# Three of eight routing heads summed by GpSimd, another threshold search, and new orders

### Which function is being tuned?

```python
# attention: 16 heads of 8, context of 64 rows
Q, K, V = split_heads(layernorm(x) @ W_Q.T + b_Q), split_heads(ctx @ W_K.T + b_K), split_heads(ctx @ W_V.T + b_V)
x = x + softmax(Q @ K^T / sqrt(8)) @ V @ W_O.T + b_O
# experts: 8 routing heads, 2 x 32 keys each, 1024 experts
xn = rms(layernorm(x)) * norm_w
sim = einsum('bthpd,hkpd->pbthk', (xn @ wq).reshape(B, T, 8, 2, 128), keys)
# per head: the 16 best of the 32 x 32 sums sim[0][i] + sim[1][j]
final_scores, experts = top16(sim[0][i] + sim[1][j])
hidden = gelu(xn @ expert_down[experts]) * relu(final_scores)
x = x + sum over heads and their 16 experts of hidden * expert_up[expert]
```

### What was edited?

In every tile, heads 5, 6 and 7 leave the path through `pair`, `find_below` and `lower`. GpSimd writes their 32 x 32 sums to SBUF (`outer`), and VectorE masks them in place (`mask`). Head 5's result is where `add_kept` adds heads 0 to 2; ScalarE keeps heads 3 and 4, and GpSimd adds those two. Each half of a tile's output is gathered from four buffers. The threshold search has a first maximum over 21 sums (`find_first`), then zeroes what isn't below its last and takes a second maximum of 87 (`find_rest`). The variance's shift and scale move from GpSimd to VectorE, the rounding of `spread` from ScalarE to GpSimd; the context is loaded with the key and value weights, and the loads are dealt to the two queues otherwise. Gelu is computed by halves. The orders of all engines, the PSUM banks and the idle matmuls are others.

```diff
+PAIRED = [5, 5, 5, 5]
+OUTER = [[5, 6, 7], [5, 6, 7], [5, 6, 7], [5, 6, 7]]
+ALONE = [[3], [3], [3], [3]]
+MORE = [[4], [4], [4], [4]]
+SUMMED = [[0, 1, 2], [2, 1, 0], [2, 0, 1], [2, 0, 1]]
+GATHERS = [4, 4, 4, 4]
...
+    ("kv", 0): 3, ("probs", 1, 0): 2, ("q", 1): 1, ("scores", 1, 0): 3, ("y", 1): 2,
...
+            def gather(t, s, h):
...
+                if h == TOTAL:
+                    was_read("lowered", t, SUMMED[t][-1])
+                    src = kept_dve(t)
+                else:
+                    src = homes[t, h]
+                    if h in OUTER[t]:
+                        pe.wait_ge(masked[t, h], 1)
...
             sp.dma_start(x_in[:, 0:BATCH_TILES, :], x_v[0]).then_inc(x_loaded[0], 16)
-            sp.dma_start(for_kv[:], for_kv_in).then_inc(for_kv_loaded, 16)
-            sp.dma_start(ctxT[:], ctxT_in).then_inc(ctx_loaded, 16)
...
+            sp.dma_start(for_q[:], for_q_in).then_inc(for_q_loaded, 16)
...
+                act.dma_start(for_kv[:], for_kv_in).then_inc(for_kv_loaded, 16)
+                act.dma_start(x_in[:, BATCH_TILES:, :], x_v[1]).then_inc(x_loaded[1], 16)
...
+            def round_spread():
+                pool.wait_ge(spread_loaded, 16)
+                nc.gpsimd.tensor_copy(spread[:], spread_f[:]).then_inc(spread_ready, 1)
...
+            def pair_few(t, q):
+
+                hs = slice(RH // 2 * q, RH // 2 * (q + 1))
+                pool.wait_ge(lists_sorted[q][t], 1)
+                add_rects(few[:, t, hs, :], FEW, t, hs).then_inc(few_ready[q][t], 1)
...
+            def outer(t, h):
+
+                pool.wait_ge(sims_ready[t], 1)
+                shape = [P, NK, NK]
+                nc.gpsimd.tensor_tensor(homes[t, h].rearrange("p (i j) -> p i j", i=NK),
+                                        sims[:, t, h, 0, :].unsqueeze(2).to_broadcast(shape),
+                                        sims[:, t, h, 1, :].unsqueeze(1).to_broadcast(shape),
+                                        ALU.add).then_inc(outer_ready[t, h], 1)
...
+            root_in(0); set_up(); add_bias(3); root_in(1); add_bias(0); add_bias(2); add_bias(1); round_spread()
+            root_attended(1); outer(1, 6); pair_few(1, 1); split(1); outer(1, 7); pair_few(1, 0); root_attended(0)
+            root_attended(3); pair_cands(1, 0); pair_cands(1, 1); outer(1, 5); pair_few(0, 1); split(3)
+            pair_few(0, 0); pair_few(3, 1); root_attended(2); pair_cands(0, 0); split(0); pair_cands(0, 1)
+            outer(0, 5); add_more(1, 4); split(2); pair_few(3, 0); outer(0, 7); pair_cands(3, 1); pair_cands(3, 0)
+            pair_few(2, 0); pair_cands(2, 0); outer(3, 5); add_more(0, 4); pair_few(2, 1); pair_cands(2, 1)
+            outer(2, 5); outer(0, 6); outer(3, 6); outer(3, 7); add_more(3, 4); outer(2, 6); add_more(2, 4)
+            outer(2, 7)
...
+            def find_first(t, q):
+
+                dve.wait_ge(few_ready[q][t], 1)
+                for h in range(RH // 2 * q, RH // 2 * (q + 1)):
+                    reached[t, h] = step(nc.vector.max(best[:, t, h, :], few[:, t, h, :]))
...
+                for h in heads:
+                    dve.wait_ge(dve_step, reached[t, h])
+                    reached[t, h] = step(nc.vector.scalar_tensor_tensor(cands_rest[:, h, :], cands[:, t, h, :],
+                                                                        best[:, t, h, MAX8 - 1:MAX8],
+                                                                        cands[:, t, h, :], ALU.is_lt, ALU.mult))
                 for h in heads:
                     dve.wait_ge(dve_step, reached[t, h])
...
+                    k = step(nc.vector.max(next_best[:, t, h, :], cands_rest[:, h, :]))
+                dve.wait_ge(dve_step, k)
+                nc.vector.scalar_tensor_tensor(cut[:, t, hs], top_sim[:, t, hs], -MARGIN, next_best[:, t, hs, MAX8 - 1],
+                                               ALU.mult, ALU.add).then_inc(cut_ready[q][t], 1)
+
+            def mask(t, h):
+
+                dve.wait_ge(outer_ready[t, h], 1)
+                dve.wait_ge(cut_ready[h // HALF_CHUNKS][t], 1)
+                pairs = homes[t, h]
+                nc.vector.scalar_tensor_tensor(pairs, pairs, next_best[:, t, h, MAX8 - 1:MAX8], pairs,
+                                               ALU.is_ge, ALU.mult).then_inc(masked[t, h], 1)
```

More of the change, by code:

```diff
@@ L35 @@
 MARGIN = float(2 ** -20)
+FEW = [(0, 1, 0, 8), (1, 3, 0, 4), (4, 4, 0, 1)]
+FEWER = sum(ni * nj for _, ni, _, nj in FEW)
+assert all(any(i0 <= i < i0 + ni and j0 <= j < j0 + nj for i0, ni, j0, nj in FEW)
+           for i in range(MAX8) for j in range(MAX8) if (i + 1) * (j + 1) <= MAX8)
 RECTS = [(1, 1, 1, 7), (2, 2, 1, 4), (4, 4, 1, 2)]
@@ L42 @@
 CANDS = 2 * NK + sum(ni * nj for _, ni, _, nj in RECTS)
[L45 to L51, removed]
+PAIRED = [5, 5, 5, 5]
[4 more added lines that the diff above has]
+GATHERS = [4, 4, 4, 4]
+OUT_ORDER = [1, 0, 2, 3]
+TOTAL = -1
 COL_WK = 0
@@ L58 @@
 COL_PAIR_MASK = COL_HEAD_MASK + GROUP
-FOR_KV = COL_PAIR_MASK + 2
+COL_CTX = COL_PAIR_MASK + 2
+FOR_KV = COL_CTX + BATCHES * CTX
 COL_EYE = 0
@@ L84 @@
[L84 to L104, removed]
@@ L190, in xattn_peer_kernel @@
         sims = sb("sims", [P, TILES, RH, 2, NK])
-        sims_hl = sb("sims_hl", [P, TILES, RH, 2, 2 * NK], F32R)
-        simsT = sb("simsT", [P, TILES, RH, P], F32R)
+        sims_hl = sb("sims_hl", [P, TILES, max(PAIRED), 2, 2 * NK], F32R)
+        simsT = sb("simsT", [P, TILES, max(PAIRED), P], F32R)
         sorted8 = sb("sorted8", [P, TILES, RH, 2, MAX8])
-        not_top = sb("not_top", [P, TILES, RH, NK])
+        few = sb("few", [P, TILES, RH, FEWER])
         cands = sb("cands", [P, TILES, RH, CANDS])
         cands_rest = sb("cands_rest", [P, RH, CANDS])
-        best = sb("best", [P, TILES, RH, TOP])
+        best = sb("best", [P, TILES, RH, MAX8])
+        next_best = sb("next_best", [P, TILES, RH, MAX8])
         top_sim = sb("top_sim", [P, TILES, RH])
-        margin = sb("margin", [P, TILES, RH])
-        lists_low = sb("lists_low", [P, TILES, RH, 2, MAX8])
+        cut = sb("cut", [P, TILES, RH])
         below = sb("below", [P, SLOTS, 2 * BANK], BF16)
[L203 to L207, removed]
+        homes = {}
+        wq_flat = wqT[:].rearrange("p h d -> p (h d)")
+        over_wq = [wq_flat[:, n * EXPERTS:(n + 1) * EXPERTS] for n in range(2)]
+        for t in range(TILES):
+            for n, h in enumerate(OUTER[t]):
+                if n == 0:
+                    homes[t, h] = kept_dve(t)
+                elif over_wq:
+                    homes[t, h] = over_wq.pop()
+                else:
+                    homes[t, h] = sb(f"outer{t}_{h}", [P, EXPERTS])[:]
+            for n, h in enumerate(ALONE[t] + MORE[t]):
+                homes[t, h] = (probsT[:, t].rearrange("p s e -> p (s e)") if n == 0 else
+                               sb(f"kept{t}_{h}", [P, EXPERTS])[:])
         geluT = sb("geluT", [P, TILES, 2, BANK])
-        y_out = sb("y_out", [P, TILES, D])
+        y_out = spread_f[:, 0:TILES * D].rearrange("p (t d) -> p t d", d=D)
         psum = stack.enter_context(nc.psum_tensor("psum", [P, BANKS * BANK], F32))
@@ L233, in xattn_peer_kernel @@
         spread_ready = sem("spread_ready")
-        v_ready = sem("v_ready")
+        bv_ready = sem("bv_ready")
+        ones_ready = sem("ones_ready")
+        k_ready = sems("k_ready", BATCHES)
         filled = sems("filled", BANKS)
@@ L250, in xattn_peer_kernel @@
         lists_sorted = [sems(f"lists_sorted{q}_") for q in range(2)]
+        few_ready = [sems(f"few_ready{q}_") for q in range(2)]
         cands_ready = [sems(f"cands_ready{q}_") for q in range(2)]
@@ L254, in xattn_peer_kernel @@
         kept_summed = sems("kept_summed")
+        outer_ready = {(t, h): sem(f"outer_ready{t}_{h}") for t in range(TILES) for h in OUTER[t]}
+        masked = {(t, h): sem(f"masked{t}_{h}") for t in range(TILES) for h in OUTER[t]}
         dve_step = sem("dve_step")
@@ L281, in claim @@
                 for of, count in sorted({of for of in held_by[b:b + n] if of is not None}):
-                    pe.wait_ge(drained[of], count)
-                drains[b] += 1
-                held_by[b:b + n] = [(b, drains[b])] * n
+                    if of in range(BANKS):
+                        pe.wait_ge(drained[of], count)
+                    else:
+                        pe.wait_ge(sims_ready[count], 1)
+                        pe.wait_ge(high_ready[count], 1)
+                if name[0] == "sims":
+                    held_by[b] = (BANKS, name[1])
+                else:
+                    drains[b] += 1
+                    held_by[b:b + n] = [(b, drains[b])] * n
                 for k in range(KEEP_WARM.get(name, 0)):
@@ L321, in project_kv @@
                 pe.wait_ge(for_kv_loaded, 16)
-                pe.wait_ge(ctx_loaded, 16)
-                pe.matmul(ps[:, 0:CTX], wkT, ctxT[:, b, 0:CTX], start=True, stop=True)
```

(132 more changed lines are left out.)

275 lines of the change are left out of this document (123 added, 152 removed), and 3 rows, old and new, of the table PLACES.

### What does the profiler show before the change?

The page is one execution under the profiler, slowest core; times in us unless marked ns, Lnnn a source line. Parts: engine busy times, 40 slices in busy tenths (PEclk is TensorE's granted clock), DMA queues, the critical chain, the costliest instruction groups (busy, mean ns, idle before and its releaser), DMA issues.

```text
span 102.7 us, 1939 instructions; the slowest of 8 cores (100.6 to 102.7 us)
## 1 busy us (share of the span) xinstructions
PE 94.4 (92%) x593; PEld 67.0 (65%) x593; DVE 76.8 (75%) x296; ACT 69.4 (68%) x98; POOL 48.0 (47%) x103
## 2 busy tenths in 40 slices
PE   5819999999999999889989999989999999999991
PEld 2116569899685976535434997739845677688990
DVE  1326499394789689989799999789599995892751
ACT  3105133725376689999998999999997479968000
POOL 1282400002269786889959859916991000026000
PEclk9995899999996699999999999999999999999999
DMA  1989990000000000000000000000000000000000
GB/s 58 227 213 305 293 330 30 6 0 0 0 0 3 6 0 3 0 3 0 0 0 3 6 0 0 26 0 0 0 0 6 0 0 9 20 0 6 0 26 26
DMA packets 2426, 4.13 MB, mean 40 GB/s; under 512 B 240, under 2 KB 1776, under 8 KB 2288
## 3 DMA queue, kind: packets, MB, share of 16 engines
q1 hardware_dynamic: 2128, 3.67, 12.5%
q10 hardware_dynamic: 288, 0.33, 1.1%
HBM read 3.74 MB, written 0.26 MB: 39 GB/s over the span
## 4 chain that ended last, share of the span: by engine, by line
PE 62%; ACT 16%; DVE 9%; DMA 5%; issue 4%; SPq 1%; DVEq 0%; ACTq 0%
PE psum L435 9%; PE psum L425 9%; ACT below L607 6%; PE psum L443 6%; PE psum L470 5%; DMA ctxT<-in_ctxT 5%; PE psum L415 5%; PE psum L370 5%; DVE scores L837 5%; PE psum L356 3%; PE psum L399 3%; PE psum L314 3%; PE psum L286 3%; PE psum L346 3%; ACT simsT L596 3%
## 5 line engine op out<-in xcount | busy, mean ns | idle before, releaser
L607 ACT ACTIVATE below<-psum,best 128x1024 bf16<-128x1024 f32 x32 | 34.7, 1135 | 3.0 <-PE psum L425 3.0
L837 DVE SCALAR_TENSOR_TENSOR scores<-psum,scores 128x1024 f32<-128x1024 f32 x17 | 20.6, 1221 | 5.5 <-PE psum L435 5.0
L425 PE MATMUL psum<-spread,simsT 128*128 128x512 f32 x64 | 23.4, 458 | 0.3 <-DVE scores L837 0.3
L435 PE MATMUL psum<-below,below_ident 128*128 128x512 bf16 x64 | 19.1, 383 | 1.0 <-ACT below L607 1.0
L711 POOL TENSOR_TENSOR probsT<-probsT,wqT 128x1024 f32<-128x1024 f32 x4 | 9.5, 2372 | 17.4 <-ACT probsT L614 17.4
L425 PEld LDWEIGHTS psum<-spread,simsT 128*128 128x128 f32 x64 | 10.9, 190 | 4.7 <-DVE scores L837 1.5
L657 POOL TENSOR_SCALAR var_eps<-mean_var 128x1 f32<-128x1 f32 x8 | 1.5, 190 | 21.0 <-DVE mean_var L733 20.6
L435 PEld LDWEIGHTS psum<-below,below_ident 128*128 128x128 bf16 x64 | 4.5, 98 | 8.3 <-ACT below L607 5.7
L566 ACT ACTIVATE probsT<-psum 128x512 f32<-128x512 f32 x8 | 4.8, 598 | 7.4 <-PE psum L356 7.3
L775 DVE TENSOR_REDUCE peak<-psum 128x8 f32<-128x512 f32 x8 | 5.4, 684 | 5.5 <-PE psum L346 5.5
L470 PEld LDWEIGHTS psum<-up,geluT 128*128 128x128 f32 x64 | 7.9, 192 | 0.9 <-DVE geluT L848 0.4
(11 more groups left out here) (85 smaller groups left out, 179.3 us busy)
## 6 DMA issues: line engine op xcount, KB each, us to landing
wqT<-in_wqT SPq DMA_DIRECT2D x1, 1024.0 KB, 9.0
spread_f<-in_spread SPq DMA_DIRECT2D x1, 512.0 KB, 10.3
downT<-in_downT SPq DMA_DIRECT2D x1, 512.0 KB, 10.1
up<-in_up SPq DMA_DIRECT2D x1, 512.0 KB, 10.6
x_in<-in_x SPq DMA_DIRECT2D x2, 128.0 KB, 4.4
keysT<-in_keysT SPq DMA_DIRECT2D x1, 256.0 KB, 6.2
out<-y_out SPq DMA_DIRECT2D x4, 64.0 KB, 1.5
for_out<-in_for_out ACTq DMA_DIRECT2D x1, 192.0 KB, 4.1
```

The costliest lines, as they stand in the source:

```text
L425: mm = pe.matmul(ps[:, s * BANK:(s + 1) * BANK], simsT[:, t, h, :], spread[:, s * BANK:(s + 1) * BANK], start=True, stop=False, skip_group ...
L435: mm = pe.matmul(bank(b + s), below_ident[:], below[:, b // 2, s * BANK:(s + 1) * BANK], start=False, stop=True, skip_group_check=True)
L607: nc.scalar.activation(below[:, p.bank // 2, :], p.ps[:], ACT.Relu, scale=-1.0, bias=best[:, t, h, TOP - 1:TOP]).then_inc(below_ready[p.ba ...
L837: ins = nc.vector.scalar_tensor_tensor(total, p.ps[:], 0.0, total, ALU.max, ALU.add)
```

### How long did it take before?

| | before |
|---|---|
| time, median of 3 | 104.87 us (104.03 to 105.12) |
| profiled execution | span 102.7 us, the slowest of 8 cores |
| TensorE (PE) busy | 94.4 us |
| VectorE (DVE) busy | 76.8 us |
| ScalarE (ACT) busy | 69.4 us, of which `find_below` 34.7 us in 32 instructions |
| GpSimd (POOL) busy | 48.0 us |
| chain that ended last | PE 62%, ACT 16%, DVE 9%, DMA 5%, issue 4% |
| idle matmuls of L286 | 22, 8.2 us busy |

### What was expected?

GpSimd was taken as the tightest engine: 62 us busy from 28 us, ending near 89, then some 6 us to a span of 95 and 2 more for the time; predicted 97.5 us, between 93.5 and 102.5.

### Did it help?

New time over old: 1.209, so slower.

The changed kernel takes 126.37 us (125.97 to 127.72) against 105.0: 1.209 times as long, with a 95% interval of 1.199 to 1.219. In some executions the cores of one die lag at a lower granted clock; a ratio with an interval leaves those out.

What follows compares the result with a forecast made beforehand.

Steps and rivals of the forecast that it cites:

- about even: VectorE: 21 sums traded for 12 sums and 12 maskings of about 1.22 us, paid for by the shorter search.
- GpSimd as the tightest engine: GpSimd: 15.4 us per tile, 62 us for four, beginning at 28 us and ending near 89 if hardly idle.
- The strongest way to the other side: GpSimd slows or waits while VectorE holds up its inputs: outer sums 3.2 us each, 10 us lost, 107 us.
- the routing's terms: TensorE 3 to 7 us less after heads, gathers and idle matmuls; ScalarE some 17 us less, no longer a bound.
- The twelve heads: TensorE: twelve heads leave pair matmuls and lowering, at 0.89 us each, 10.7 us less.
- the gathers: TensorE: output halves gathered from four buffers in place of two, 64 more transposes, 7.4 us more.
- The start: GpSimd can begin once the first similarities are copied, at 28 us, or a microsecond or two earlier with shorter loads.

### Why was the prediction wrong?

It was forecast that the kernel gets faster, 97.5 us from 104.87, and it got 21% slower, 126.37.

**The main cause: VectorE stood still behind GpSimd's reads.** The step that failed was that VectorE's work would stay "about even", the shorter threshold search paying for three more operations of full width. In that sum the new maskings were priced by a sum of the same width that reads one of its tensors from PSUM (1.22 us), and the new search as shorter than the old. The maskings, the search's second step (which zeroes what isn't below the first maximum's last) and the cut (four heads' thresholds at once) read two tensors from SBUF, and they stood still while GpSimd ran instructions that read SBUF: a cut of four columns took 1.34 us in the median and 0.17 at the least. On the slowest core these three lost 18.5 us, of VectorE's rise from 76.8 to 99.8 us. Without these waits it would have been 81.3 us, so the work itself was sized 4.5 us too low. With GpSimd's twelve outer sums replaced by fills that last as long but read nothing, the kernel took 114.2 us, VectorE 84.7 us and a cut 0.16 to 0.20 us, with VectorE's program untouched. From ScalarE's first `find_below` (the first masked head) to the end each core had taken 66.4 to 66.6 us before and took 76.3 to 79.8 us after the change; with the fills it took 63.1 to 66.0. The kernel before shows why nothing in its profile warned of it: its sums read PSUM beside SBUF, and its search ran on instructions with one tensor from SBUF (0.23 us for 87 columns).

The Trainium skill's page "SBUF — State Buffer", in "Who interferes with whom", says that a VectorE instruction with two inputs in SBUF contends with a GpSimd instruction that reads SBUF, not with one that only writes it. The trace agrees on both halves: a cut took 1.34 us in the median with the sums and 0.17 with the fills.

**GpSimd as the tightest engine: wrong.** It was forecast to be busy for 62 us from 28 us on, hardly idling, and to end near 89. The size came out, 61.9 us for the groups in that sum, partly by luck: an unhindered outer sum took 1.91 us, less than the 2.37 assumed, and the rest took more (20.7 us for pairing candidates where 18.4 were forecast, 6.7 for splits and roots where 5.2 were). Its first outer sum began at 29.0 us. What failed is that it would hardly idle: its last sum ended at 108.8. It waited 11.8 us for VectorE's sorted lists alone, 10.0 of them after 44 us, and 7.3 with the fills in place of the sums: a part of the time GpSimd waited for a VectorE that had waited for GpSimd.

**The strongest way to the other side had the roles reversed.** It was said that VectorE might hold up GpSimd's sums, at 3.2 us each, for 107 us. Some were (2.9 us for two late sums), but the larger loss was VectorE's, and with all of its work in one queue every stop delayed what TensorE and ScalarE waited for (ScalarE waited 10.6 us for cuts).

**TensorE and ScalarE: the routing's terms were near, TensorE's total was not.** The twelve heads took 14.8 us of pair and lowering time away (42.5 to 27.7 us; forecast 10.7 by the chain), the gathers added 9.1 (9.3 to 18.4; forecast 7.4), and ScalarE lost 15.6 (forecast 17). From the first masked head on TensorE was busy 6.1 us less, as the forecast 3 to 7, but before it 9.4 us more, so that its total rose from 94.4 to 97.6. How much of the relief could have reached the end isn't shown: with the outer sums replaced by fills the stretch from the first masked head on took 63.1 us in place of 66.4 on the slowest core, and 58.4 with the maskings left out too, but neither kernel does all of the work. In the changed kernel the largest share of the chain of waits was VectorE's (39%, TensorE 34%).

**The start was not in the sum.** It was taken to be at least as early. On the slowest core the first masked head started at 44.7 us in place of 36.3, so that of the span's 21.8 us 8.4 came before it and 13.4 after. The last 1.2 us before that head were a cut's wait behind an outer sum (1.35 us for the cut, from 43.26 us on). TensorE's granted clock was 0.66 of full on average from 20 to 40 us, with stretches at 1.2 GHz, where it was 0.91 before (1.00 on the seven other cores). In front of and inside them it ran long rows of narrow matmuls that the old order had split up: sixteen of 32 columns and twenty-four of 18, the latter in 3.72 us, where eight had taken 0.80 before. That these rows brought the clock down isn't shown. With six idle matmuls added, a core that kept the clock began its first masked head at 37.7 us and spanned 115.9, one that didn't began at 46.1 and spanned 124.0. Even with the full clock up to 40 us a core thus ends some 13 us later than the slowest one before. With eight idle matmuls and one step of scores moved the kernel took 124.33 us in the median (122.31 to 133.35): the slowest core counts, and in the profiled execution two cores still lost the clock.

**What stays open.** With the outer reads gone 114.2 us remain, 9.6 above the 104.6 of the kernel before in those runs. By the cores' spans all of it lies before the first masked head, which started at 41.7 to 48.1 us in place of 34.1 to 36.3, as the stretch behind it was no longer than before on any core. Leaving out the maskings too gave 107.58, with that start at 47.5 us on the slowest core. But no run gave all cores the old start without the waits, so what the late start costs by itself isn't settled, nor is how it divides between TensorE's clock and the new orders: with six idle matmuls added, the cores that kept the clock started at 37.5 to 37.7 us.

### What carries over to other kernels?

Before work is moved to GpSimd, list which VectorE instructions will run beside it and count their tensors in SBUF: a row with one input in PSUM (here 1.22 us) was no price for a row with both in SBUF (1.28 us undisturbed, and up to 10.16 us beside GpSimd's sums). A duration far above the shortest of the same instruction (here 1.34 us against 0.17 for a cut) can be a wait inside the instruction that no view of waits shows; lay the other engine's timeline beside it. Taking such waits from some instructions doesn't take away GpSimd's reads: with the search and the cut on one input from SBUF, a masking inherited the wait.

### What did the runs show that was not expected?

- A masking lost not one turn but all of them, and why is open: with search and cut on one input it stood 10.16 us, through the sums that GpSimd ran back to back until 88.5 us, though 87-column steps in the changed kernel got through after one sum each (2.03 us at the longest).
- The wait goes both ways: in the changed kernel two late outer sums took 2.9 us in place of 1.91, each beside a masking.
- Eight cores with the same program differ by up to 8.6 us in the start of the first masked head, later where TensorE's granted clock was lower: 37.5 to 46.1 us with six idle matmuls, at 0.98 and 0.68 of the full clock from 20 to 40 us.
